# Products that nothing reads, placed in TensorE's stream around the end of attention and the start of the MLP

### What does this kernel compute?

```python
h = layernorm(x, gamma1, beta1)
Q, K, V = (h @ W + b for W, b in ((Wq, bq), (Wk, bk), (Wv, bv)))      # 16 heads of 32
attn = softmax(where(causal, Q @ K.T / sqrt(32), -inf))
x1 = x + (attn @ V) @ Wo + bo
h2 = layernorm(x1, gamma2, beta2)
x2 = x1 + gelu(h2 @ W1 + b1) @ W2 + b2                                # 512 -> 2048 -> 512
return x + gate * (x2 - x)
```

### What does the change do?

Products whose results nothing reads are issued in five places: two in each of the last four steps of the block before the last, one in each step of the last block, fourteen behind the last product of attention, five ahead of the transposes of the second, third and fourth row tile of the MLP, and twenty-four behind the last transposes, once the first tile's normalised rows have been split. They write banks of PSUM that are free at that point. Nothing else changes.

```diff
+            def keep_streaming(ps, products):
+
+                for _ in range(products):
+                    pe.matmul(ps[:, :], qs[(GROUPS - 1) % 3][0:KROWS, 0, 0:P], ks[(GROUPS - 1) % 2][0:KROWS, 0, 0, :],
+                              start=True, stop=True)
+
+            def keep_pace(n):
+
+                b, k = steps[n]
+                narrow = b == NB - 2 and blocks[b][2] - offset(n) <= P
+                if narrow or b == NB - 1:
+                    pe.wait_ge(unit_free, len(units) - 1)
+                    keep_streaming(ps_m[len(units) % RING], 2 if narrow else 1)
...
                 for u in rest:
                     unit(u)
+                keep_pace(n)
             for n in range(len(steps) - LAG, len(steps)):
                 weigh(n)
+            keep_streaming(ps_m[len(units) % RING], 14)
...
+            def keep_streaming(bank, products):
+
+                for _ in range(products):
+                    pe.matmul(bank[:, :, :], cts[0][:, 0, 0:P], cts[0][:, 1, :], start=True, stop=True)
+
             for t in range(TT):
                 project_out(t)
             for t in range(TT):
+                if t:
+                    keep_streaming(turned[t], 5)
                 transposes(t)
+            pe.wait_ge(ht_split, 1)
+            keep_streaming(turned[0], 24)
             for f in range(KF):
                 hidden(f)
```

### What does the profiler show before the change?

The page is one execution under the profiler, slowest core; times in us unless marked ns, Lnnn a source line. Parts: engine busy times, 40 slices in busy tenths (PEclk is TensorE's granted clock), DMA queues, the critical chain, the costliest instruction groups (busy, mean ns, idle before and its releaser), DMA issues. The chain is left out here.

```text
span 523.7 us, 7714 instructions; the slowest of 8 cores (514.2 to 523.7 us)
## 1 busy us (share of the span) xinstructions
PE 459.3 (88%) x2965; PEld 322.2 (62%) x2965; DVE 280.5 (54%) x587; ACT 199.2 (38%) x457; POOL 142.2 (27%) x112
## 2 busy tenths in 40 slices
PE   0484798998988999899999999999996749999996
PEld 0342477686667888644564564576765538888885
DVE  2639186385493079676586646446111765743343
ACT  2222613335114661144463347456531553333310
POOL 1061661704514321000002002002013564637400
PEclk9956898998999999999999999999955959999999
DMA  7933046073073499452247256000002353423002
GB/s 196 319 116 100 1 116 224 2 219 123 3 215 84 109 262 269 123 108 61 63 90 173 61 123 141 2 3 3 3 1 67 143 155 82 107 55 81 1 0 80
DMA packets 33607, 53.48 MB, mean 102 GB/s; under 512 B 3088, under 2 KB 10384, under 8 KB 33568
## 3 DMA queue, kind: packets, MB, share of 16 engines
q1 hardware_dynamic: 33504, 52.91, 37.6%
q0 software_dynamic: 32, 0.07, 0.0%
q10 hardware_dynamic: 34, 0.02, 0.0%
HBM read 40.27 MB, written 12.58 MB: 101 GB/s over the span
## 5 line engine op out<-in xcount | busy, mean ns | idle before, releaser
L1226 ACT ACTIVATE probs<-ps_s 128x256 f32<-128x256 f32 (+15 forms) x288 | 83.9, 379 | 107.4 <-PE ps_s L1362 104.0
L1353 PE MATMUL ps_s<-q_stack,k_stack 98*128 98x256 f32 (+15 forms) x288 | 67.6, 327 | 0.6 <-ACT probs L1226 0.5
L1353 PEld LDWEIGHTS ps_s<-q_stack,k_stack 98*128 98x128 f32 x288 | 49.3, 199 | 29.7 <-ACT probs L1226 24.9
L1257 DVE TENSOR_REDUCE mpart<-ps_m 128x1 f32<-128x512 f32 x72 | 47.9, 688 | 29.8 <-PE ps_m L109 29.7
L1548 POOL TENSOR_TENSOR w_lo<-w_stage,w_hi 128x512 fp32r<-128x512 f32 x32 | 47.6, 1516 | 34.4 <-ACT w_hi L1563 34.4
L1201 POOL TENSOR_TENSOR cx<-o_sb,rec_b 128x512 f32<-128x512 f32 (+1 forms) x5 | 5.3, 1057 | 185.4 <-DVE rec_b L1297 185.4
L109 PE MATMUL ps_m<-k_stack,q_stack 96*128 96x512 f32 x120 | 52.9, 444 | 2.3 <-DVE mpart L1257 1.4
L1376 PE MATMUL ps_o<-probs,v_all 128*32 128x256 f32 (+15 forms) x576 | 46.4, 396 | 0.4 <-issue 0.2
L1260 DVE CUSTOM_DVE_ANT_0 junk_b<-ps_m,mask_keys 128x512 bf16<-128x512 f32 x48 | 32.5, 690 | 24.9 <-PE ps_m L109 24.2
L1381 PE MATMUL ps_sum<-probs,ones 128*32 128x256 f32 (+15 forms) x576 | 45.2, 388 | 0.0
L109 PEld LDWEIGHTS ps_m<-k_stack,q_stack 96*128 96x128 f32 x120 | 22.5, 188 | 23.9 <-DVE mpart L1257 14.1
(11 more groups left out here) (210 smaller groups left out, 923.7 us busy)
## 6 DMA issues: line engine op xcount, KB each, us to landing
k_stack<-k_scratch SPq DMA_DIRECT2D x48, 256.0 KB, 5.0
k_scratch<-qk_out SPq DMA_DIRECT2D x16, 512.0 KB, 7.4
w_stage<-in_w SPq DMA_DIRECT2D x32, 256.0 KB, 3.3
xtf<-in_xt SPq DMA_DIRECT2D x4, 1024.0 KB, 8.2
xn<-in_x SPq DMA_DIRECT2D x4, 1024.0 KB, 10.5
q_stack<-q_scratch SPq DMA_DIRECT2D x12, 256.0 KB, 6.6
q_scratch<-qk_out SPq DMA_DIRECT2D x4, 512.0 KB, 9.7
nrm<-in_wk SPq DMA_DIRECT2D x1, 1024.0 KB, 13.4
```

Source lines behind the costliest of these rows:

```text
L1226: nc.scalar.activation(probs[n % PROBS][:, h, off:end], ps_s[(HG * n + h) % SCORE_BANKS][:, off:end], ACT.Exp, scale=SCALE).then_inc(exp_d ...
L1257: nc.vector.tensor_reduce(out, ps[:, :], AX.X, ALU.max).then_inc(unit_free, 1)
L1353: mm = pe.matmul(ps[:, off:end], ks[g % 2][0:MROWS, k // CT, h, k % CT * P:(k % CT + 1) * P], qs[g % 3][0:MROWS, h, off:end], start=True, ...
```

### How long did it take before?

| what | value |
|---|---|
| median of 3 runs | 524.68 us (522.89 to 525.08) |
| profiled execution | 525.47 us; slowest core's span 523.7 us, fastest core's 514.2 us |
| TensorE busy, core 5 | 459.3 us (88%) |
| VectorE, ScalarE busy | 280.5 us (54%), 199.2 us (38%) |
| granted clock of TensorE, core 5, 384 to 396 us | 0.50 |
| the same, 400 to 404 us | 0.50 |
| the same, 406 to 416 us | 1.00 |
| the same, 420 to 432 us | 0.50 |
| the same, 434 to 436 us | 1.00 |
| granted clock, 378 to 397 us, cores 0 to 7 | 0.73, 0.91, 0.82, 0.88, 0.82, 0.58, 0.73, 0.73 |
| spans, cores 0 to 7 | 520.5, 514.9, 515.3, 517.8, 514.2, 523.7, 522.0, 521.2 us |

### Did it help?

The edit saved 0.84% of the run time.

The changed kernel takes 520.4 us (519.57 to 528.99, 7 runs) against 524.68 us before; the ratio is 0.9916, 95% interval [0.9888, 0.9943], so some 4.4 us less. In a later comparison (experiment 5) the ratio was 0.9945 [0.9915, 0.9975], so some 2.9 us less.

What follows compares the result with a forecast made beforehand. TensorE was taken to bound the kernel where the change acts. On core 5, -6.3 + 3.7 - 2.2 - 2.2 = -7.0 us; with core 6 or 3 perhaps then slowest, 6 us less: 518.5 us, range 514.5 to 522.5 us.

Steps and rivals of the forecast that it cites:

- the products keep TensorE's clock at 1.00: In attention's narrow steps and the MLP's waits, where the clock falls to 0.50, the added products hold it up.
- -6.3 + 3.7 us for the 16 products in the steps: Attention's last two blocks, core 5: 6.3 us saved by the held clock, 3.7 us paid for 16 products at 0.23 us.
- the fall in the narrow steps: Attention's narrow steps on core 5: the granted clock falls to 0.50 there; the lower clock costs 6.3 us.
- 2.2 us for each warm start: Out-projection and first hidden products: each loses 2.2 us by starting at the lower clock, which the change wins back.
- the out-projection's gain pass whole through the layernorm: Out-projection's 2.2 us reaches the first hidden slice through VectorE's layernorm work, which starts from the last projected tile.
- the products in the waits cost nothing when the clock is up: The fourteen take 3.2 us inside the 4.10 us wait; the fives and twenty-four fit into waits for VectorE.
- The 5.5 us that the forecast gave for the fives and the twenty-four: MLP: these products take 5.5 us and fit into waits for VectorE, if the clock stays up.
- The way to a slower time that the forecast named: Clock not held: 16 products add 6.9 us, fourteen and twenty-four overrun waits; about 532 us; chance of slower 0.07.

Runs made afterwards that it cites:

- experiment 5: The change and the change without the 16 products inside attention's steps, each against the kernel before on one chip: ratios 0.9945 and 0.9946 (522.63 and 523.84 us).

### Why the kernel became faster, and by less than the forecast

The forecast was 518.5 us (514.5 to 522.5), and the kernel took 520.4 us. That the products keep TensorE's clock at 1.00 where it had been at 0.50 was right, and so was the direction. The sum was too large: it has 6.2 us, and the two comparisons gave 4.4 and 2.9 us. The part of it that failed is the one for attention.

- **Main cause of the gain: the products in TensorE's waits, that is the fourteen behind attention's last product, the fives ahead of the transposes and the twenty-four behind them.** They let the out-projection and the first two hidden slices start at the full clock. From attention's last product to the first output product of the MLP the mean of eight cores fell from 39.02 to 35.55 us. With these products alone, and none in the attention's steps, the kernel takes 0.9946 [0.992, 0.9972] of the time before (0.9961 [0.9924, 0.9999] in another comparison); the whole change, beside the first of these, 0.9945 [0.9915, 0.9975]. With only the 16 products inside the attention's steps it is 1.0033 [0.999, 1.0076], with the 16 and the fourteen 0.9975 [0.9935, 1.0014]. The gain follows the waits' products.

- **The step that failed: -6.3 + 3.7 us for the 16 products in the steps, two in each of the last four steps of one block and one in each of the eight of the next, booked on the slowest core.** Both terms were right for that core of that one execution. At the lower clock it took 15.8 us from the last block's third step to its last product where another took 9.5 us, and the 16 cost 3.6 us, or 0.22 us each: from the last transpose of row maxima to attention's last product, the tail of attention, a core with the 16 takes 22.7 us, and one without them that keeps the clock 19.1 us. But the price is paid by every core in every execution, and the loss isn't: without the 16 eleven of 24 profiled cores kept the clock, and the tail's mean is 21.5 us, 1.2 us less than with them. The products cap the tail (25.5 to 22.7 us at worst) and lengthen it in the mean, and the two about cancel in the time. Side by side, without the 16 the eight cores' spans average 515.6 us and the slowest core's is 521.7 us, 6.1 us above; with them it is 517.5 and 521.1 us, 3.6 us above. Where the forecast took 2.6 us off the slowest core for attention, the runs show 0.6 us, inside their scatter. With the 16 as the only change, the average core went from 518.8 to 521.1 us. The forecast had noticed that a core that keeps the clock pays, and still took one core's loss in one execution for the kernel's. It also placed the fall in the narrow steps at the end of the block before the last: on all thirteen cores that lost the clock it came 9 to 11 us behind that transpose of maxima, in the second or third step of the last block, whose score products are 224 and 192 columns wide. The eight products in those narrow steps stand ahead of that, where no core lost it; a kernel without these eight alone was not run.

- **Why the worst tail isn't the kernel's time.** The slowest core is chosen by when it arrives as much as by its tail: the cores reached the last transpose of maxima at 366.5 to 377.5 us in the eight profiles, a spread of 11 us over all and of 4.8 to 10.0 us within one execution, which arises ahead of the products. A core's bad tail counts in full only when that core is late as well. In the profile of before, core 5 happened to be both, by luck of that execution, with the longest tail of the eight and an arrival within 1 us of the last. One late arrival shows a lost clock much earlier: with the 16 as the only change, the core that arrived at 376.7 us has these windows from 200 to 240 us (from, to, width; busy us and instructions of TensorE, its weight loads, VectorE, ScalarE and GpSimd; then the granted clock, 0.92 and 0.66, where six other cores have 1.00 in both; the DMA share, GB/s):

```profile
200.00:220.00 20.00, 16.50 (x65) 12.73 (x64) 12.05 (x30) 0.00 (x0) 0.00 (x0) 0.92 0.75 200
220.00:240.00 20.00, 19.48 (x83) 9.84 (x81) 12.81 (x27) 7.62 (x16) 0.00 (x0) 0.66 0.43 96
```

- **Mis-sized: 2.2 us for each warm start (the out-projection, and then the hidden slices, beginning at the full clock), 4.4 us in all.** The out-projection gained 2.0 us in the mean (13.1 to 11.1 us) and the two hidden slices 2.1 us (7.7 to 5.6 us); close. But 0.5 us of it in the mean, and up to 1 us on four cores, was given back between the transposes, since GpSimd's residual-plus-bias waits for the bias row, whose load lands 3.9 to 4.5 us after it is issued on these four cores and 2.5 to 2.7 us on the others. The row was as late on two cores of the kernel before (3.9 and 4.0 us), and its slower out-projection hid that. The forecast had the out-projection's gain pass whole through the layernorm; with the row loaded earlier the transposes take 6.0 us on all eight cores again. Together the warm starts were worth 3.5 us.

- **Right: the products in the waits cost nothing when the clock is up.** The fourteen took 3.5 us of 4.1 us, and from the last transposes to the first hidden product it is 8.2 us as against 8.1 us. The 5.5 us that the forecast gave for the fives and the twenty-four is that of the twenty-four alone (24 x 0.23 us); with the fives it is 9.0 us, and that fitted too. The way to a slower time that the forecast named, products that run at the lower clock and overrun their waits, was seen only where the 16 were left out: on two cores the fourteen took 5.8 us there and the wait grew to 6.0 us.

- **Open.** The change measured 0.9916 in one comparison and 0.9945 in a later one, with intervals that overlap; what lies between them, if anything, wasn't settled. Whether the 16 are worth anything to the slowest core isn't settled either: the two ratios side by side leave some 0.3% (1.6 us) to each side.

The Trainium skill, in "TensorE: Matmul & The Clock Gate", under "What's actually happening", says that "the default state is throttled, and activity releases the throttle"; the traces agree: with the 16 as the only change the slowest core's clock was 1.00 up to attention's last product and 0.52 as the out-projection began, after an idle wait of 4.1 us; with the fourteen in that wait it was 1.00.

### What carries over to other kernels?

Fill TensorE's waits with products that nothing reads before a dense stretch: here they cost nothing where they ended before the wait did, and two such places gave 3.5 us. Products that stand in the path are another matter: count them on every core, weigh them against the loss over many cores and executions, not against the worst core of one profile, and run the free ones alone first. And once a stretch begins sooner, see what else is timed from it: here a 256 KB load at the head of the stage took back up to 1 us.

### What did the runs show of the hardware that was not expected?

The clock can fall on a core whose records show TensorE as busy as on a core that keeps it. In one profile without the 16, core 5 and core 6 ran the same steps, and from the last transpose of row maxima on they were busy alike: all of the ninth microsecond, 0.83 us of the tenth, all of the eleventh. On core 5 the clock stayed at 1.00, on core 6 it fell from 1.00 in the ninth to 0.50 in the eleventh. Which cores lose it changes from profile to profile (four of eight, seven of eight, two of eight in the three without the 16). What decides it was not tried.

It can also fall behind a short wait, on some cores and not on others. In the second profile of the change, core 6 waited 1.87 us, began the hidden products at the full pace and then went on at the lower one for some 3 us, as the 0.63 us of its products show:

```profile
425.51 0.50 PE L57 MATMUL ps_h<-h_hi,w_hi 128*128 128x512 f32 x1 [1.87 <-DVE h_lo L1636]
426.31 0.39 PE L57 MATMUL ps_h<-h_hi,w_hi 128*128 128x512 f32 x1
427.09 0.63 PE L57 MATMUL ps_h<-h_hi,w_hi 128*128 128x512 f32 x1
...
429.65 0.63 PE L57 MATMUL ps_h<-h_hi,w_hi 128*128 128x512 f32 x1
430.64 0.39 PE L57 MATMUL ps_h<-h_hi,w_hi 128*128 128x512 f32 x1
```

Its bias row came late (GpSimd waited 4.47 us for it), and its two slices took 7.2 us instead of 5.6 us. In the five profiles with all the products in the waits, ten cores waited 1.85 to 1.91 us at that place, and two of them lost the clock so; the thirty that waited 1.45 to 1.60 us all kept it.

All eight cores ran the MLP's dense products at 1.00 from 434 to 510 us. The Trainium skill, in "TensorE: Matmul & The Clock Gate", under "Seeing it yourself", tells to budget 1.95 GHz instead of 2.4 GHz for sustained dense products on all cores; this profile differs, and for this execution it decides.
